# Attention stage: the expert products of a token tile in one group of six per four key tiles, value products in groups of two, one and one tile

**Trace summary.** The page is one execution under the profiler, slowest core; times in us unless marked ns, Lnnn a source line. Parts: engine busy times, 40 slices in busy tenths (PEclk is TensorE's granted clock), DMA queues, the critical chain, the costliest instruction groups (busy, mean ns, idle before and its releaser), DMA issues. The chain is left out here.

```text
span 2994.0 us, 50156 instructions
## 1 busy us (share of the span) xinstructions
PE 2737.8 (91%) x17696; PEld 1272.4 (42%) x17696; DVE 1169.3 (39%) x2469; ACT 2341.7 (78%) x3176; POOL 325.2 (11%) x564
## 2 busy tenths in 40 slices
PE   5888878679999999799999987999999979999999
PEld 2577767533333334333333344333333343333333
DVE  7877778632222224422222235222222252222222
ACT  2577773369998996589999965989999749998998
POOL 0377764200000001000000010000000000000000
PEclk9999999789999999899999998999999989999999
DMA  3000004660403003703040028040400171304000
GB/s 117 4 0 0 0 32 153 206 121 1 54 10 60 1 15 108 159 1 54 1 69 1 15 73 184 10 55 1 68 1 8 57 191 26 54 1 54 1 8 22
DMA packets 78298, 149.55 MB, mean 50 GB/s; under 512 B 9817, under 2 KB 39769, under 8 KB 73369
## 3 DMA queue, kind: packets, MB, share of 16 engines
q1 hardware_dynamic: 78104, 146.96, 22.1%
HBM read 95.35 MB, written 51.45 MB: 49 GB/s over the span
## 5 line engine op out<-in xcount | busy, mean ns | idle before, releaser
L1111 ACT ACTIVATE att_probs<-att_s_ps 128x1024 f32<-128x1024 f32 x2048 | 1931.9, 1030 | 276.3 <-PE att_s_ps L1051 276.3
L1062 PE MATMUL att_pv_ps<-att_probs,values 128*17 128x512 f32 x8192 | 983.7, 598 | 2.1 <-DVE att_mixed L1126 2.1
L1146 DVE TENSOR_TENSOR att_biased<-att_x_ps,att_bpair 128x512 f32<-128x512 f32 x256 | 177.1, 692 | 1515.4 <-PE att_x_ps L1086 1515.4
L1051 PE MATMUL att_s_ps<-qst,kst 50*128 50x512 f32 x4096 | 757.4, 447 | 1.1 <-ACT att_probs L1111 1.1
L1051 PEld LDWEIGHTS att_s_ps<-qst,kst 50*128 50x128 f32 x4096 | 309.4, 186 | 626.1 <-ACT att_probs L1111 602.5
L1086 PE MATMUL att_x_ps<-att_wp,xt 128*128 128x512 f32 x1536 | 499.5, 433 | 13.1 <-DVE att_wp L1122 13.1
L1062 PEld LDWEIGHTS att_pv_ps<-att_probs,values 128*17 128x17 f32 x8192 | 188.1, 97 | 501.5 <-issue 334.1
L1086 PEld LDWEIGHTS att_x_ps<-att_wp,xt 128*128 128x128 f32 x1536 | 250.2, 189 | 224.1 <-issue 185.4
L325 PE MATMUL sweep_pred<-state,wr 128*128 128x128 f32 x2048 | 272.6, 288 | 50.2 <-DVE state L310 31.5
L325 PEld LDWEIGHTS sweep_pred<-state,wr 128*128 128x128 f32 x2048 | 248.8, 198 | 74.7 <-DVE state L310 54.6
L357 POOL TENSOR_TENSOR sweep_free<-sweep_kept,drive 128x128 f32<-128x128 f32 x512 | 248.8, 513 | 181.5 <-ACT sweep_kept L333 180.4
(11 more groups left out here) (139 smaller groups left out, 1080.2 us busy)
## 6 DMA issues: line engine op xcount, KB each, us to landing
pieces<-pr_piece SPq DMA_DIRECT2D x64, 512.0 KB, 3.2
qst<-pieces SPq DMA_DIRECT2D x72, 256.0 KB
kst<-pieces SPq DMA_DIRECT2D x72, 256.0 KB
xy<-in_x SPq DMA_DIRECT2D x16, 512.0 KB, 7.4
proj_x<-in_x SPq DMA_DIRECT2D x16, 512.0 KB, 4.1
x<-proj_x SPq DMA_DIRECT2D x16, 512.0 KB, 2.9
acc<-x SPq DMA_DIRECT2D x16, 512.0 KB, 5.4
att_wpair<-in_wexp SPq DMA_DIRECT2D x16, 512.0 KB, 24.7
```

The costliest lines, as they stand in the source:

```text
L1051: ins = nc.tensor.matmul(s_ps[:, u % BANKS, h, :], kst[rows, g % 2, pair, kt * P:(kt + 1) * P], qst[rows, g % 2, pair, it * SPAN:(it + 1) ...
L1062: ins = nc.tensor.matmul(pv_ps[32 * h:32 * h + VC, :], values[:, kt, g * GH + h, :], probs[:, (2 * key + h // 2) % SLOTS_OF_PROBS, h % 2, ...
L1111: nc.scalar.activation(probs[:, u % SLOTS_OF_PROBS, :, :], s_ps[:, u % BANKS, :, :], ACT.Exp, scale=HD ** -0.5).then_inc(exp_done, 1)
L1146: nc.vector.tensor_tensor(biased[:], x_ps[:], bpair[:, g % 2, :], ALU.add).then_inc(x_taken, 1)
```

**Old kernel.**

| | before |
|---|---|
| median of 3 runs | 2987.49 us |
| profiled execution, its own time | 2995.34 us |
| profiled execution, span | 2994.0 us |
| granted TensorE clock, mean | 0.967 |
| TensorE (PE) busy | 2737.8 us, 91% |
| ScalarE (ACT) busy | 2341.7 us, 78% |
| VectorE (DVE) busy | 1169.3 us, 39% |
| exponentials, line 1111 | 1931.9 us busy, 276.3 us idle before them, all for scores |

**Computes.**

```python
qkv = (x @ W_qkv + b_qkv).reshape(B, S, 3, H, hd)
q, k, v = (qkv[:, :, 0], qkv[:, :, 1], qkv[:, :, 2])
attn = jnp.einsum('bqhd,bkhd->bhqk', q, k) / jnp.sqrt(jnp.asarray(hd, x.dtype))
attn = jax.nn.softmax(attn, axis=-1)
attn_out = jnp.einsum('bhqk,bkhd->bqhd', attn, v).reshape(B, S, D)
...
expert_out = jnp.einsum('bsd,edf->bsef', x, W_experts) + b_experts
moe_out = jnp.einsum('bsef,bse->bsf', expert_out, combine)
return attn_out + moe_out
```

**Modification.** The six expert products of a token tile, which were issued as three and three in two turns, are issued together once per four key tiles, starting with the second such turn; the last tile's follow after the loop. The value products of four key tiles go as two tiles, one tile and one tile, between the scores. `x_ps` is used in the order of four expert tiles and then the turned span, in `uses_before`, in TensorE's waits and in VectorE's order.

```diff
 def uses_before(span, tile):
 
-    return 4 * span + max(span - 1, 0) + tile + (1 if span and tile else 0)
+    return (NT + 1) * span + tile
...
                 def turn_back(span):
 
                     pe.wait_ge(mixed_ready, span + 1)
-                    pe.wait_ge(x_taken, uses_before(span + 1, 0) + (1 if span + 1 < SPANS_OF_BATCH else 0))
+                    pe.wait_ge(x_taken, uses_before(span, NT))
...
-                def experts(half):
-
-                    tile = half // 2
+                def experts(tile):
+
                     span, n = tile // NT, tile % NT
                     g = span // QS
-                    if half % 2 == 0:
-                        pe.wait_ge(w_ready, 2 * g + 2)
-                        if tile:
-                            pe.wait_ge(x_taken, uses_before(span, n))
+                    pe.wait_ge(w_ready, 2 * g + 2)
+                    if tile:
+                        pe.wait_ge(x_taken, uses_before(span, n))
                     at = slice((tile % (QS * NT)) * P, (tile % (QS * NT) + 1) * P)
-                    for i in range(3 * (half % 2), 3 * (half % 2) + 3):
-                        x_part, w_part, q = PIECES[i]
+                    for i, (x_part, w_part, q) in enumerate(PIECES):
                         ins = nc.tensor.matmul(x_ps[:], xt[:, x_part, q, at], wp[:, g % 2, w_part, q, :],
                                                start=(i == 0), stop=(i == len(PIECES) - 1))
-                    if half % 2:
-                        ins.then_inc(e_psum, 1)
+                    ins.then_inc(e_psum, 1)
...
-                for key in range(0, KEYS, 2):
+                for key in range(0, KEYS, 4):
                     scores(key)
                     if key % KT == 4 and key >= KT:
                         turn_back(key // KT - 1)
...
                         products(key - 2)
                         products(key - 1)
                     scores(key + 1)
-                    experts(key // 2)
+                    if key:
+                        experts(key // 4 - 1)
+                    scores(key + 2)
+                    products(key)
+                    scores(key + 3)
+                    products(key + 1)
+                experts(KEYS // 4 - 1)
                 products(KEYS - 2)
                 products(KEYS - 1)
                 turn_back(SPANS_OF_BATCH - 1)
...
-                    if span:
-                        empty_products(span - 1)
-                    take_experts(span, 0)
-                    if span:
-                        take_turned(span - 1)
-                    for n in range(1, NT):
+                    for n in range(NT - 1):
                         take_experts(span, n)
...
-                empty_products(SPANS_OF_BATCH - 1)
-                take_turned(SPANS_OF_BATCH - 1)
+                    if span < SPANS_OF_BATCH - 1:
+                        empty_products(span)
+                        take_experts(span, NT - 1)
+                    else:
+                        take_experts(span, NT - 1)
+                        empty_products(span)
+                    take_turned(span)
```

More of the change, by code:

```diff
@@ L1135, in take_turned @@
                                             ALU.mult).then_inc(x_taken, 1)
-                    vec.wait_ge(x_taken, uses_before(span + 1, 0) + (2 if span + 1 < SPANS_OF_BATCH else 1))
+                    vec.wait_ge(x_taken, uses_before(span + 1, 0))
                     at = acc[:, it * NT:(it + 1) * NT, g * GH * HD:(g + 1) * GH * HD]
```

**After the run.** The edit saved 1.5% of the run time.

| | before | after |
|---|---|---|
| median | 2987.97 us (4 runs, 2987.4 to 2990.04) | 2942.32 us (4 runs, 2940.65 to 2950.31) |
| ratio | | 0.9846, 95% interval 0.9829 to 0.9863 |
| span of the profiled execution | 2994.0 us | 2939.4 us |
| PE busy | 2737.8 us | 2716.1 us |
| exponentials idle for scores | 276.3 us | 222.3 us |

The change makes the kernel 45.7 us faster. The two profiled executions differ by 54.6 us, but the attention stage of the first batch entry begins at 614.3 us of the span after and at 622.1 before, in code that the change doesn't touch. From there to the end the difference is 46.8 us, and that is the number to explain.

The account below looks back on a forecast made before the run. The prediction took TensorE to set the pace in the attention stage. Gains of 31 us (turns), 13 (transposes) and 12 (batch starts) summed to 56 us, giving 2930 us, with a range of 2902 to 2968.

Parts of the forecast that it names:

- pace setter: Attention stage: TensorE sets the pace, its groups following without a gap, 4.08 us a turn of two key tiles.
- Fewer expert groups: Attention turns: four key tiles take 8.04 us in place of 8.16, saving 0.12 us, 31 us over 256 turns.
- The transposes: Attention stage: transposes no longer right behind an expert product VectorE must first take; 12.8 us of TensorE waiting goes.
- The start of a batch entry: Four batch starts: scores and value products fill the 3.37 us wait for split weights; about 3 us each, 12 in all.
- waits for free score buffers: Batch starts: scores of the third and fourth tile wait about 1.3 us for ScalarE to free banks, giving some gain back.
- The risk named for the other side: Attention turns: uneven score arrival makes TensorE wait for ScalarE, say 0.4 us in each of 256: 46 us slower, 3033 us.

**Why the prediction was right, but for one term.**

The prediction was 2930 us, from a gain of 56 us in three terms: 31 us from fewer groups of expert products, 13 us from the transposes and 12 us from the start of a batch entry. Measured: 2942.3 us, a gain of 45.7, ratio 0.9846 (0.9829 to 0.9863). The direction, the range and the pace setter were right; the first term was mis-sized.

**The main cause.** TensorE works almost without a gap in the attention stage and sets its time, so whatever shortens TensorE's own sequence shortens the kernel. Four things shortened it. With the six expert products of a tile in one group and one value group more, a turn of four key tiles went from 8.13 to 8.06 us: about 19 us over 256 turns by the starts in the trace. With the transposes of a finished span away from the expert products, they cost TensorE 0.58 us in place of 0.84: 16 us over 60 spans. With the first expert products a turn later, TensorE no longer stands 3.2 to 3.4 us for split weights at the start of each of four batch entries: about 11 us are left of that. And 2 us are waits that the prediction didn't name: in three places value products had waited for VectorE, busy with rows of the next entry. That makes the four entries 47.6 us shorter in the trace. From the first attention stage to the end it is 46.8 us, and between the medians 45.7.

**Fewer expert groups: right in kind, 31 us forecast, 18 to 19 measured.** The prediction priced three more products in a group at 0.21 us each, the time of 512 columns at 2.4 GHz, and came to 1.54 us for six. The changed kernel took 1.60 us. Within a group the first two products start 0.34 us apart and the others 0.23. These rows of the kernel after are one group of six cut off at its second product and at its fourth, so their first column gives those starts:

```profile
2417.45 1.33 PE L1083 MATMUL att_x_ps<-att_wp,xt 128*128 128x512 f32 x5
2417.92 0.86 PE L1083 MATMUL att_x_ps<-att_wp,xt 128*128 128x512 f32 x3
```

0.47 us for two products. With three products at 0.233, a group of three costs 0.90 - 0.70 = 0.20 us for its beginning and end; by the prediction's 0.21 a product it was 0.26. Less the 0.13 us of one more value group, 0.07 us a turn is left, where 0.12 was forecast: 18 to 19 us in place of 31. These 12 us are why the gain fell short. The transposes gave 3 us more than forecast, the start 1 less, the unnamed waits 2 more, and 2 us of what the four entries gained are missing between the medians. With the six cut into three and three in the changed kernel and nothing else moved, the kernel took 2990.5 us, 48 us more, where 256 times 0.20 is 51 and 256 times 0.26 would be 67. The warning stood in the trace before: in the projection's groups of six, products of the same shape already started 0.23 us apart (576.01 to 576.94 us, four intervals).

The Trainium skill, in "TensorE: Matmul & The Clock Gate", section "Back-to-back issue gap", says that the spacing in a stream of weight loads and matmuls is set by both and not by the columns alone. The trace is in keeping with that, as the 0.233 us a product is more than the 0.213 of columns, but no run shows that the load is what adds the rest. The page gives about 131 ns as the sustained spacing for 512 columns, and there the trace differs by a factor of 1.8, so the measured 0.233 us decides.

**The transposes: 13 us forecast, 16 by the trace.** The prediction took the 12.8 us of recorded waiting for VectorE. The delay from a score group's start to the transposes was 0.28 us longer and their own step 0.02 us shorter, 0.26 us each in 60 places. With the transposes put back behind the expert products and all groups left as the change has them, the kernel took 2960.7 us, ratio 0.9893 against 0.9846, which is 14 us (18 by its trace), and the 12.8 us of waiting came back to the digit.

**The start of a batch entry: 12 us forecast, 9 to 11 measured.** The prediction took away waits of 3.37 us for split weights in each of four entries and gave some back. With TensorE made to wait for the split weights again, the changed kernel took 2956.6 us, ratio 0.9882, 11 us more; the four batch entries in its trace are 9.4 us longer. So the size was nearly right, but not what is given back. The prediction's 1.3 us of waits for free score buffers didn't come: 0.27 us is recorded there, and the same 0.27 us stood there before the change. What seems to have taken some of the gain is the clock, which the prediction left out. Before the last entry TensorE had done nothing for 12.2 us, and the granted clock was 0.50 (1.2 GHz) from the entry's first matmul at 2404.7 us to 2413.5, then 1.00; before the change it was 0.50 from 2447.2 to 2460 us. In such stretches of all four entries TensorE was busy 36.3 us in the changed kernel and 32.5 in the one before, as it now works where it waited. If a microsecond at half clock does half the work, the 3.8 us more lose about 2 us of the 13.1 us of waiting that went. That is an estimate from these numbers, and it comes close to the 11 us booked.

**The risk named for the other side** was 0.4 us a turn of waiting for an exponential to free a score buffer. It didn't come in the changed kernel, where TensorE's score rows have 2.0 us of idle time in all. It is real, though. With the two single value tiles of a turn joined into a pair, so that two score groups meet, TensorE waits 0.65 us a turn, a turn takes 8.65 us, and the kernel takes 3093 us.

What stays open: why products with their own 128 x 128 weights start 0.23 us apart and not 0.21. A load takes 0.19 us and, from the third on, starts with the matmul before its own, but no run changed the loads. The 2 us of waits for VectorE have no run of their own either. And the range of the measurements, 0.17% on either side, would allow each of the terms some 5 us either way; that they add up rests on the starts in the traces.

**What to carry to other kernels.**

On an engine that never idles, count the changes of group in a turn and price each kind from the starts of two groups of different length; here 0.20 us for expert products, 0.12 to 0.13 for value products. A longer group is worth only that difference, and the price of one more matmul in it is read from the distance of starts inside the longest group of the same shape anywhere in the trace, not from columns and clock. A wait that is taken out of a stretch at half clock gives back less than its length, because the work that takes its place is slower there (value products of one tile 1.84 us at a granted clock of 0.50, 0.98 at 1.00). A buffer with two users needs room on both sides: moving a short user away from the one before can put it against the one behind, as the transposes between value products and expert products did (2989.5 us, no gain), and an early product that waits for a slow preparation blocks everything in program order behind it.

**What the runs showed of the hardware.**

- Products of 128 x 128 weights and 512 columns start 0.233 us apart in a group at full clock, from the second on (the first two 0.34), while one group of six takes 1.60 us to the next group's start and one of three 0.90.
- Value products of one key tile (eight matmuls with 17 columns of weights, four side by side) take 0.98 us to the next group's start, of two tiles 1.84, so 0.86 a tile and 0.12 for the change of group.
- With the value products of two tiles joined into a pair, the score unit that needs the buffer of an exponential just begun started 1.61 us after the scores which that exponential reads: 0.54 us from those scores' start to the exponential's, and 1.07 us from there on.
- At the start of a batch entry value products of one tile take 1.84 us at a granted clock of 0.50, and 0.98 us at 1.00; scores 1.15 and 0.66. The first ratio is 1.88 and the second 1.74, less than the clock's factor of two.
